# An attention and feed-forward layer with 2:4 selection: first batch's stack transfers by pair of row groups on two queues, and unread products on TensorE through the lead-in and the first batch

**Trace summary.** How to read it: one execution, slowest core, us unless ns; L and a number is a source line. 1 busy time by engine, 2 the same in 40 slices (tenths; PEclk the granted TensorE clock), 3 DMA queues, 4 the chain that set the end, 5 groups by cost and what they waited for, 6 DMA issues and landing times.

```text
span 1203.8 us, 19247 instructions
## 1 busy us (share of the span) xinstructions
PE 1054.2 (88%) x6944; PEld 547.2 (45%) x6944; DVE 933.5 (78%) x1879; ACT 716.5 (60%) x1036; POOL 458.3 (38%) x691
## 2 busy tenths in 40 slices
PE   4157777999999999999999999999999898989874
PEld 2012223545454545455455545454545454544564
DVE  5386566989889898988898979888897889792535
ACT  2005465767676767767676767676767566676511
POOL 5103100183516552464338441845166423324110
PEclk8557587999999999999999999999999898999978
DMA  4400120004100320013000500031002200000000
GB/s 164 56 11 19 26 51 3 11 20 71 16 20 19 50 38 11 19 35 61 2 19 25 77 5 20 19 68 20 20 2 37 49 2 19 2 20 2 18 10 9
DMA packets 22366, 34.49 MB, mean 29 GB/s; under 512 B 3584, under 2 KB 12928, under 8 KB 21888
## 3 DMA queue, kind: packets, MB, share of 16 engines
q1 hardware_dynamic: 22272, 33.27, 14.0%
HBM read 12.29 MB, written 4.19 MB: 14 GB/s over the span
## 4 chain that ended last, share of the span: by engine, by line
PE 65%; ACT 14%; DVE 12%; issue 5%; POOL 2%; SPq 1%; DMA 1%; ACTq 0%; POOLq 0%; DVEq 0%
PE ps_s L511 17%; PE ps_o L527 12%; ACT prob L678 11%; PE ma L619 9%; DVE row_max L785 6%; PE ma L607 5%; PE ma L609 4%; PE ma L608 4%; PE mb L540 3%; PE ps_m L497 3%; PE ma L593 2%; PE mb L561 2%; PE mb L576 1%; ACT oT_sb L685 1%; PE mb L582 1%
## 5 line engine op out<-in xcount | busy, mean ns | idle before, releaser
L785 DVE TENSOR_REDUCE row_max<-ps_m 128x1 f32<-128x512 f32 x1024 | 664.3, 684 | 170.9 <-PE ps_m L497 165.4
L678 ACT ACTIVATE prob<-ps_s 128x1024 f32<-128x1024 f32 x512 | 524.9, 1025 | 318.3 <-PE ps_s L511 307.7
L511 PE MATMUL ps_s<-q_stack,k_stack 26*128 26x512 f32 x1024 | 273.8, 512 | 53.6 <-ACT prob L678 45.8
L497 PE MATMUL ps_m<-k_stack,q_stack 24*128 24x512 f32 x1024 | 273.0, 526 | 45.5 <-DMA k_stack<-feat_hi 23.6
L527 PE MATMUL ps_o<-prob,v_aug 128*32 128x512 f32 x2048 | 286.1, 632 | 0.0
L511 PEld LDWEIGHTS ps_s<-q_stack,k_stack 26*128 26x128 f32 x1024 | 104.7, 187 | 357.0 <-ACT prob L678 273.2
L607 PE MATMUL ma<-feat_rest,wgu_sb 128*128 128x256 f32 x512 | 159.2, 311 | 12.1 <-DVE hid L822 10.5
L608 PE MATMUL ma<-feat_high,wgu_sb 128*128 128x256 f32 x512 | 145.8, 285 | 0.0
L609 PE MATMUL ma<-feat_high,wgu_sb 128*128 128x256 f32 x512 | 145.8, 285 | 0.0
L619 PE MATMUL ma<-wd_sb,hid 128*128 128x256 f32 x512 | 132.4, 399 | 5.3 <-DVE hid L822 3.1
L497 PEld LDWEIGHTS ps_m<-k_stack,q_stack 24*128 24x128 f32 x1024 | 102.0, 192 | 61.1 <-DVE row_max L785 29.0
(11 more groups left out here) (97 smaller groups left out, 1062.3 us busy)
## 6 DMA issues: line engine op xcount, KB each, us to landing
q_stack<-feat_hi SPq DMA_DIRECT2D x128, 64.0 KB
xT_sb<-in_xT SPq DMA_DIRECT2D x8, 512.0 KB, 3.7
q_stack<-feat_lo SPq DMA_DIRECT2D x64, 64.0 KB
xr<-in_x SPq DMA_DIRECT2D x16, 256.0 KB, 2.7
out<-xr SPq DMA_DIRECT2D x16, 256.0 KB, 2.2
k_stack<-feat_hi SPq DMA_DIRECT2D x64, 32.0 KB
prob<-in_wg SPq DMA_DIRECT2D x1, 1024.0 KB, 5.9
prob<-in_wu SPq DMA_DIRECT2D x1, 1024.0 KB, 7.9
```

Of the source, the lines that this page charges most:

```text
L497: nc.tensor.matmul(ps_m[:, n % M_BANKS, :], q_stack[b.parity][rows, place, qt * P:(qt + 1) * P], k_stack[b.parity][rows, place // 4, :], s ...
L511: mm = nc.tensor.matmul(ps_s[:, n % 2, :], k_stack[b.parity][rows, g // GROUPS, kt * P:(kt + 1) * P], q_stack[b.parity][rows, place:place ...
L678: nc.scalar.activation(prob[:, at:at + 2, :], ps_s[:, :, :], ACT.Exp, scale=SCALE).then_inc(exp_done, 1)
L785: nc.vector.tensor_reduce(row_max[:, q % 2, qt % 2, g, place % 4:place % 4 + 1], ps_m[:, n % M_BANKS, :], AX.X, ALU.max).then_inc(maxed, 1)
```

**Old kernel.**

| what | value |
|---|---|
| time, median of 3 runs | 1200.41 us (1199.96 to 1201.63) |
| time of the profiled execution | 1205.57 us |
| span of the profiled execution | 1203.8 us |
| TensorE busy | 1054.2 us (88%) |
| VectorE busy | 933.5 us (78%) |
| ScalarE busy | 716.5 us (60%) |
| GpSimd busy | 458.3 us (38%) |
| mean granted TensorE clock, share of full speed | 0.926 |

**Task.**

```python
q, k = rope(x @ Wq.T), rope(x @ Wk.T)          # [8, 32, 512, 8], [8, 8, 512, 8]
v = x @ Wv.T
attn = softmax(q @ k.T / sqrt(8))              # each key head serves 4 query heads
x = layernorm(x + (attn @ v) @ Wo.T)
h = silu(x @ w_gate) * (x @ w_up)
h = keep_two_largest_of_every_four(h)
x = layernorm(x + h @ w_down)
```

**Change tried.** Six things are changed. (1) For the first batch the 24 transfers of q's first half and of k are sorted by pair of row groups, with a semaphore for each pair; the first pair's six q transfers are issued by ScalarE, behind its second `pT` copy, and the other 18 by SyncE. The scores by query wait at tiles 0, 16, 32 and 48 for the pair that they read. (2) The rotation of q's second half goes from VectorE to GpSimd, behind the rotation of k. (3) GpSimd's laying and splitting of the gate and up weights, ahead of which it then builds v, waits until VectorE has made the three splits. (4) TensorE makes products of a constant tile (128x128 by 128x256) that nobody reads, into the bank `ma`: 20 at the start, 16 behind the first q, k, v, 60 ahead of the first row-maximum tiles, 6 behind each pair of these in the lead-in, and 7 in most slots of step 0 up to slot 25. (5) The first two q, k, v products of the second batch come three slots later in the lead-in. (6) In the later batches the transfers are issued in the order of pairs, all by SyncE.

```diff
--- before.py
+++ after.py
@@ -79,6 +79,12 @@
     ((26, 1), "ott5", "B"), ((28, 1), "mt0", "M"), ((30, 1), "ott6", "B"),
 ]
 
+
+
+FILL_START, FILL_QKV, FILL_WAIT, FILL_MAX, FILL_KEY = 20, 16, 60, 6, 7
+
+QKV_SLOTS = [slot for (slot, _), name, _ in MB_USES if name.startswith("qkv")]
+
 LAG = {"Z": 2, "A": 1, "M": 1, "B": 0, "F": -1}
 
 
@@ -86,7 +92,7 @@
 Q0, K0, Q1 = range(CHUNKS)
 ROPE_AT, ROPE_ORDER = (6, 7, 8), (0, 2, 1)
 SPLIT_AT = (10, 12, 14)
-STACK_IN = (16 * (3 + 3) * GROUPS, 16 * 3 * GROUPS)
+STACK_IN = (16 * (3 + 3) * 2, 16 * 3 * 2)
 ROPE_CHUNKS = ((0, P), (P, P), (2 * P, KV * HD))
 
 
@@ -129,6 +135,15 @@
     @property
     def index(self):
         return self.count(1, 0)
+
+
+def mb_uses(step, slot, half):
+
+    for at, name, stage in MB_USES:
+        if step.first == -1 and stage == "Z":
+            at = (at[0] + 3, at[1])
+        if at == (slot, half):
+            yield name, stage
 
 
 def mb_count(step, name):
@@ -225,6 +240,7 @@
         cos_sb = sb("cos_sb", [P, TT, HD])
         sin_sb = sb("sin_sb", [P, TT, HD])
         half_neg = sb("half_neg", [P, 2])
+        filler = sb("filler", [P, P + HALF], F32R)
 
         v_raw = sb("v_raw", [P, TT, KV * HD])
         rot_s = [sb(f"rot_s{n}", [P, TT, w]) for n, w in enumerate((P, KV * HD))]
@@ -288,6 +304,7 @@
         consts_set = sem("consts_set")
 
         stack_set = sem("stack_set")
+        filler_set = sem("filler_set")
         weights_split = sem("weights_split")
         weights_high = sem("weights_high")
         rest_made = sem("rest_made")
@@ -302,7 +319,8 @@
         split_made = sem("split_made")
         first_q_step = sem("first_q_step")
         first_k_step = sem("first_k_step")
-        stack_in = [sem("stack_in0"), sem("stack_in1")]
+
+        stack_in = [[sem(f"stack_in{half}{pair}") for pair in range(2)] for half in range(2)]
         scored = sem("scored")
         maxed = sem("maxed")
         max_split = sem("max_split")
@@ -369,7 +387,8 @@
 
             w = KV * HD if u == K0 else P
             eng.wait_ge(mb_read, mb_count(b.plus(-LAG["A"]), f"pT{u}"))
-            eng.wait_ge(stack_in[u // Q1], b.count(STACK_IN[u // Q1], 0))
+            for pair in range(2):
+                eng.wait_ge(stack_in[u // Q1][pair], b.count(STACK_IN[u // Q1], 0))
             eng.sem_inc(passed, 1)
             ops.tensor_copy(feat_hi[0:w, u, :], feat_T[0:w, u, :]).then_inc(high_cast, 1)
             eng.wait_ge(high_cast, b.count(CHUNKS, u + 1))
@@ -403,6 +422,25 @@
 
         BOUNDS = ((ALU.is_ge, 2.0), (ALU.is_ge, 1.0), (ALU.is_ge, 0.0), (ALU.is_le, 1.0))
 
+        def send_q(eng, b, half, pair):
+
+            u = (Q0, Q1)[half]
+            eng.wait_ge(split_made, b.count(CHUNKS, u + 1))
+            for part, at in ((feat_hi, 0), (feat_hi, 8), (feat_lo, 16)):
+                for g in (2 * pair, 2 * pair + 1):
+                    row = ROWS * g + at
+                    eng.dma_start(q_stack[b.parity][row:row + 8, 4 * half:4 * half + 4, :].bitcast(F32),
+                                  part[g:P:GROUPS, u, :].bitcast(F32)).then_inc(stack_in[half][pair], 16)
+
+        def send_k(eng, b, pair):
+
+            eng.wait_ge(split_made, b.count(CHUNKS, K0 + 1))
+            for part, at in ((feat_hi, 0), (feat_lo, 8), (feat_hi, 16)):
+                for g in (2 * pair, 2 * pair + 1):
+                    row = ROWS * g + at
+                    eng.dma_start(k_stack[b.parity][row:row + 8, :, :].bitcast(F32),
+                                  part[g:KV * HD:GROUPS, K0, :].bitcast(F32)).then_inc(stack_in[0][pair], 16)
+
         @block.sync
         def _(sp):
             sp.dma_start(wqkv_raw[:], wqkv).then_inc(wqkv_in, 16)
@@ -411,25 +449,6 @@
                 sp.dma_start(dst[:], src).then_inc(early_in, 16)
             for dst, src in ((wo_sb[:], wo), (gu_in(0), wg), (gu_in(1), wu), (wd_sb[:], wd)):
                 sp.dma_start(dst, src).then_inc(weights_in, 16)
-
-            def send_q(b, half):
-
-                u = (Q0, Q1)[half]
-                sp.wait_ge(split_made, b.count(CHUNKS, u + 1))
-                for part, at in ((feat_hi, 0), (feat_hi, 8), (feat_lo, 16)):
-                    for g in range(GROUPS):
-                        row = ROWS * g + at
-                        sp.dma_start(q_stack[b.parity][row:row + 8, 4 * half:4 * half + 4, :].bitcast(F32),
-                                     part[g:P:GROUPS, u, :].bitcast(F32)).then_inc(stack_in[half], 16)
-
-            def send_k(b):
-
-                sp.wait_ge(split_made, b.count(CHUNKS, K0 + 1))
-                for part, at in ((feat_hi, 0), (feat_lo, 8), (feat_hi, 16)):
-                    for g in range(GROUPS):
-                        row = ROWS * g + at
-                        sp.dma_start(k_stack[b.parity][row:row + 8, :, :].bitcast(F32),
-                                     part[g:KV * HD:GROUPS, K0, :].bitcast(F32)).then_inc(stack_in[0], 16)
 
             def move_x(unit, store):
 
@@ -460,11 +479,18 @@
                     sp.wait_ge(mb_filled, mb_count(step, "qkv3"))
                     sp.dma_start(xT_sb[:], xT[bA.plus(1).index]).then_inc(xT_in, 16)
                 if bA.real:
-                    if bA.first == 0 and bA.r is None:
-                        sp.wait_ge(stack_set, 2)
+                    sp.wait_ge(stack_set, 2)
                     sp.wait_ge(pv_done, bA.plus(-2).count(32, 32))
-                    send_q(bA, 0)
-                    send_k(bA)
+                    if bA.first == 0:
+
+                        send_k(sp, bA, 0)
+                        send_q(sp, bA, 0, 1)
+                        send_k(sp, bA, 1)
+                    else:
+                        for pair in range(2):
+                            send_q(sp, bA, 0, pair)
+                        for pair in range(2):
+                            send_k(sp, bA, pair)
                 if bB.real:
                     move_maxima(step, bB, 2)
                 if bF.real:
@@ -472,7 +498,8 @@
                 if bB.real:
                     move_x(Unit(bB, 0), False)
                 if bA.real:
-                    send_q(bA, 1)
+                    for pair in range(2):
+                        send_q(sp, bA, 1, pair)
                 if bB.real:
                     move_maxima(step, bB, 3)
                 if bM.real:
@@ -484,13 +511,20 @@
 
         @block.tensor
         def _(pe):
+            def fill(count):
+
+                for _ in range(count):
+                    nc.tensor.matmul(ma[:, 0:HALF], filler[:, 0:P], filler[:, P:P + HALF], start=True, stop=True)
+
+            pe.wait_ge(filler_set, 1)
+            fill(FILL_START)
             pe.wait_ge(early_in, 16 * 3)
 
             def max_scores(b, n):
 
                 g, place, qt = max_tile(n)
-                if n in (0, 32):
-                    pe.wait_ge(stack_in[n // 32], b.count(STACK_IN[n // 32], STACK_IN[n // 32]))
+                if n in (0, 16, 32, 48):
+                    pe.wait_ge(stack_in[n // 32][n // 16 % 2], b.count(STACK_IN[n // 32], STACK_IN[n // 32]))
                 if n % 2 == 0:
                     pe.wait_ge(maxed, b.count(TILES, n - 1 if n else 0))
                 rows = slice(ROWS * g, ROWS * g + SCORE_ROWS)
@@ -563,10 +597,10 @@
                 elif name.startswith("pT"):
                     u = int(name[2:])
                     pe.wait_ge(consts_set, 1)
-                    if b.r is None and b.first == 0 and u == K0:
-                        pe.wait_ge(first_k_step, 3)
-                    elif b.r is None and b.first == 0:
-                        pe.wait_ge(first_q_step, 3 if u == Q0 else 6)
+                    if b.first == 0 and u == Q0:
+                        pe.wait_ge(first_q_step, 3)
+                    elif b.first == 0:
+                        pe.wait_ge(first_k_step, 3 if u == K0 else 6)
                     else:
                         pe.wait_ge(rot_step, b.count(9, 3 * u - 6))
                     pe.sem_inc(passed, 1)
@@ -639,9 +673,20 @@
                 if first:
                     for tt in range(TT):
                         side_mb(step.plus(tt // 2 - 1), f"qkv{tt}", step.plus(1))
+                    fill(FILL_QKV)
                 for slot in range(SLOTS):
+                    if first and slot == SLOTS - LEAD:
+                        fill(FILL_WAIT)
                     for half in range(2):
                         burst(step, slot, half)
+                        if first and slot >= SLOTS - LEAD:
+                            fill(FILL_MAX)
+                        if bB.first == 0 and half == 0 and not bF.real and slot not in QKV_SLOTS and slot < WINDOW[0] + GU_AT:
+
+                            if slot > WINDOW[0]:
+                                pe.wait_ge(ma_read, ma_count(Unit(bB, 0), "wo"))
+                            if slot != WINDOW[0] + WO_AT:
+                                fill(FILL_KEY)
                         for unit, at in units(step, slot):
                             if half == 0 and at == WO_AT:
```

(19 more changed lines are left out.)

**Effect.**

| what | before | after |
|---|---|---|
| time, median of 4 runs | 1200.20 us | 1157.17 us (1155.31 to 1159.42) |
| time of the profiled execution | 1205.57 us | 1158.16 us |
| span of the profiled execution | 1203.8 us | 1156.1 us |
| TensorE busy | 1054.2 us (88%) | 1076.9 us (93%) |
| mean granted TensorE clock | 0.926 | 0.979 |

What follows compares the result with a forecast made beforehand. The prediction took the kernel, where the change acts, to be bound by one serial chain and then by TensorE at its lower clock: 1200.4 - 20 - 2 - 14 = 1164 us, range 1154 to 1179.

Steps and rivals of the forecast that it cites:

- The start of the first tiles: Lead-in, ahead of the first row-maximum tiles: they could start near 34 us instead of 54.95, 20 us off the path.
- VectorE's split of q: Lead-in: the split takes 4.74 + 4.89 us beside GpSimd's long weight instructions; the change takes these out of its way.
- hold the split until 23 us: Lead-in: GpSimd's rotation of the second q remains beside the split, done near 23 us, ten earlier.
- the first pair's transfers: Lead-in: six on each queue take about 4 us to issue and land some 6 us later.
- The 48 first tiles: Lead-in, 24 pairs of tiles at 0.84 + 0.70 us and some gaps each: about 2 us off in all.
- VectorE set the pace: Lead-in's tiles: at full clock the two products take half as long, and VectorE's twice 0.70 us sets the pace.
- Step 0, forecast 14 us: First batch's light slots: unread products keep the clock mostly up, a slot takes about 3.6 us, 20 slots give 14 us.
- The way to the other side: Lead-in and step 0: clock stays low, unread products add some 45 us against 20 gained, 1225 us; slower had chance 0.03.

**Why the prediction was right.**

The forecast was 1164 us (1154 to 1179), from 20 us less ahead of the first tile, 2 us in the lead-in's tiles and 14 us in step 0; the change brought 43 us, 1157.17 us against 1200.20, 3 us inside the lower end of the range. The direction and the two main mechanisms (the serial chain ahead of the first tiles, and TensorE's clock in step 0) held. What sets the pace of the first tiles was read wrongly, and each of the three stretches gave more than its term.

**The main cause.** The first row-maximum tiles of the first batch started 24.4 us earlier, and TensorE then ran these tiles and all but 3.4 us of step 0 (the first batch's own step) at 2.4 GHz, where the mean granted clock had been 0.50 and 0.76. The parts add up. The earlier start alone, with no unread product, took 1184.4 us, against 1202.0 us of the kernel before beside it: 17.6 us. With the seven products in the slots of step 0 as well it took 1168.3 us, 16 us less again. The unread products of the lead-in bring it to the 1157.2 us, another 11 us. It is the last of the three that needs the first: all the unread products with the old lead-in took 1201.3 us (0.9989), because in its trace step 0 gained 16 us too and the first tiles lost 17.6 us.

**The start of the first tiles, forecast 20 us, measured 24.4 us (24.7 us by the first row maximum).** The prediction said that VectorE's split of q was slow because GpSimd's long weight instructions ran beside it, and that the transfers then waited in a row of 24. Both are shown. With the weight work held back, and nothing else, the split took 0.42 + 0.69 us instead of 4.74 + 4.89, and the first row maximum came 11.2 us earlier. With all the change but the second queue and the tiles' wait by pair, and with q sent ahead of k, it came 12.2 us later than with the whole change; 1.9 us of that lay ahead of the transfers, so some 10 us are theirs. Without the unread products it came 3.4 us later: the first q, k, v products took 2.9 us for four instead of 1.6, and the transposes 1.06 us instead of 0.63. That last part is not the same in every execution, as the run with one queue had the products and still took 2.93 us for its first four. With 11.2, some 10 and some 3 us the three add up to about the 24.7 us.

The slow split agrees with the Trainium skill, "SBUF — State Buffer", section "SBUF: two separate sides", by which VectorE and GpSimd share a pair of ports that an instruction of either (of VectorE's, one with two inputs in SBUF, for example) holds to its end: beside GpSimd instructions of 4.8 us VectorE's took 4.7 to 4.9 us, and 0.4 to 0.7 us without them.

The term was short in two places. The prediction let GpSimd's rotation of the second q hold the split until 23 us; its instructions took 1.6 us at most, and the split ended at 19.35 us. And it gave the unread products no part in the start. Behind the split its sum came out by two misses of opposite sign: the first pair's transfers took 6.4 us to issue, not about 4, as k's part was split only at 21.6 us, and the last of them landed 4.8 us after its issue began, not some 6. Moving the rotation of the second q to GpSimd brought next to nothing, as far as the traces tell: against the kernel with the weight work alone held back the split of q ended 3.2 us earlier, and 3.0 us of that were there when the first q had been rotated. No run moved it alone.

**The 48 first tiles, forecast 2 us, measured 3.0 us.** The forecast had VectorE set the pace, at twice 0.70 us a pair (from 0.84 + 0.70 us that is 3.4 us in 24 pairs, and not 2). This step was wrong: TensorE set it, as six unread products cost 0.91 us at full clock, which with two tiles makes 1.34 us. The 35.0 us also hold two q, k, v products of the next batch, 1.29 us each, that came ahead of the tiles in the kernel before.

**Step 0, forecast 14 us, measured 17.9 us.** The first 20 slots, which the term was for, gave 12.1 us (4.35 to 3.74 us a slot, against 3.6 forecast). The twelve slots behind them, which the prediction left out, gave 5.8 us: their mean clock had been 0.83 and is now 1.00. So the term was somewhat too large for its own slots, and the sum of step 0 too small for the slots left out. That it is the clock, and that it needs products in step 0 itself, is shown by leaving out just those seven a slot: the clock was at 1.00 as step 0 began and averaged 0.57 from 20 to 40 us into it, step 0 took 137.5 us instead of 120.1, and the kernel 1176.7 us.

**The way to the other side.** The prediction's adverse case was a clock that stays low in spite of the products, so that they only add to TensorE's work, some 45 us (its own figures, 1.5 us in 21 slots and 1.3 us behind 24 pairs, make 63 us). It is real, but in the lead-in alone: with the old lead-in and the products the tiles took 55.6 us instead of 38.0, at a clock of 0.50 throughout, which ate the 16 us that step 0 gained. In the changed kernel the 60 products run straight into the first tiles (they end at 30.66 us, where the tiles begin), and these start at full clock. That this is why the case did not come about there is read from the traces and not tested: with one queue the tiles began behind a wait of 9.9 us at 1.2 GHz, and the clock still rose 9 us later.

Three things stay open. How much of the 10 us is due to the second queue and how much to the order was not tried apart; 3.2 us of it are the wait for the second pair. The seven products a slot were not tried alone in the kernel before. And fewer than 60 products were not tried; in the trace of the changed kernel the first pair's last transfer landed at 29.99 us, so that the first tile, at 30.59 us, could have started at most 0.6 us earlier.

**What to carry to other kernels.**

Shorten a start-up chain first, by keeping another engine's long instructions from running beside a short one on the chain and by sending first what is read first; only then fill TensorE's gaps. Unread products paid in the gaps of step 0, whether it began at full clock (120.1 us) or at the low one (121.9 and 123.1 us), against 138.0 us without them. In the lead-in they paid where they led without a break into the first tiles; with the old lead-in, where they ended ahead of a wait and went on among tiles at the low clock, they cost 17.6 us. Read the granted clock stretch by stretch: the mean of 0.926 over the run hid a lead-in at 0.50 and a first batch at 0.76.

**What the runs showed of the hardware.**

A busy TensorE did not by itself come up to full clock. With the old lead-in and the unread products it was busy for all of 55.6 us, on pairs of 24-row tiles and six 128-row products, at a granted clock of 0.50. In the changed kernel the 60 unread products back to back began at the low clock, and their stretch shows the rise (windows of 10 us, after):

```profile
20.00:30.00 10.00, 9.28 (x60) 9.31 (x61) 2.63 (x4) 0.59 (x1) 4.83 (x5) 0.72 0.45 76
30.00:40.00 10.00, 10.00 (x56) 6.62 (x54) 6.43 (x10) 0.58 (x3) 8.99 (x2) 1.00 0.55 67
```

With one queue and both pairs awaited, TensorE idled ahead of its tiles too, and began them at 1.2 GHz, but was at full clock from about 51 us on. The timeline of TensorE there:

```profile
47.09 0.79 PE L526 MATMUL ps_m<-k_stack,q_stack 24*128 24x512 f32 x2
47.81 1.65 PE L511 MATMUL ma<-filler 128*128 128x256 f32 x6
49.26 2.53 PE L590 MATMUL mb<-wqkv_sb,xT_sb 128*128 128x384 f32 x4
51.71 0.50 PE L526 MATMUL ps_m<-k_stack,q_stack 24*128 24x512 f32 x2
52.14 0.97 PE L511 MATMUL ma<-filler 128*128 128x256 f32 x6
```

Six unread products took 1.65 us before the four q, k, v products of 128 rows and 0.97 us behind them. In the kernel with the old lead-in these products come ahead of the wait, not among the tiles. What the engine did just before the rise is thus seen, but it is not shown that these products raise the clock. In the kernel with the seven products of step 0 alone two such groups of q, k, v products also came among the first tiles, 2.93 us each, and the clock stayed at 0.50 until 89.7 us, 13 us into step 0.

In step 0 itself the seven products a slot brought the clock up from 0.50: in that kernel the mean was 0.51 from 70 to 90 us and 1.00 from 90 to 110 us, and over step 0 it was 0.95, against 0.76 in the same kernel with no unread product.
